# Cross-attention kernel on one core: start-up loads and splits reordered, last rounds and last normalisation redistributed

### What is the reference?

```python
def proj(t, W, b):
    t = t.transpose(0, 2, 1) @ W.T + b
    return t.reshape(N, nc, CHUNK, H, Dh)
...
scores = jnp.einsum('bnqhd,bnkhd->bnhqk', qh, kh) * scale
km = masks[:, 0, :].reshape(N, nc, CHUNK)
scores = scores + jnp.where(km[:, :, None, None, :] > 0, 0.0, NEG)
attn = jax.nn.softmax(scores, axis=-1)
out = jnp.einsum('bnhqk,bnkhd->bnqhd', attn, vh).reshape(N, T, C)
out = out @ W_out.T + b_out
out = out.transpose(0, 2, 1) * masks
...
out = _chunk_attn(q, k, v, masks, W_in, b_in, W_out, b_out) + x
mu = jnp.mean(out, axis=2, keepdims=True)
var = jnp.mean(jnp.square(out - mu), axis=2, keepdims=True)
return (out - mu) * jax.lax.rsqrt(var + EPS)
```

### What does the change do?

At the start the first context block is loaded first, ahead of the input weights, and the output weights come behind the second context block, with a semaphore of their own. The low part of the first block's second half is made by VectorE and no longer by GpSimd, and VectorE splits the input weights before the output weights. The small matmuls for the output bias move from the front of TensorE's program to behind the first block's query projections. In the rounds B < 0 GpSimd turns the mask into rows before the second low part of its round. In the rounds of B = 32 VectorE makes the low part of the attention ahead of the statistics. For the last batch five of the eight normalisation pieces stay on ScalarE, two go to VectorE and one to GpSimd, and the stores wait for the pieces that they need.

```diff
@@ -182,16 +186,13 @@
 
         @block.sync
         def _(sp):
-            sp.dma_start(w_raw, w_in_t.rearrange("(h p) n -> p h n", p=P)).then_inc(w_loaded, 16)
-            sp.dma_start(wo_raw, w_out_t.rearrange("(h p) n -> p h n", p=P)).then_inc(w_loaded, 16)
-            sp.dma_start(b_cols[:, :], b_in).then_inc(w_loaded, 16)
-            sp.dma_start(bo_cols[:, :], b_out).then_inc(w_loaded, 16)
-
 
             def load_ctx(n):
                 if not block_there(0, n):
                     return
-                wait(sp, ctx_lo_done, 2 * (n - BLOCKS + 1))
+                wait(sp, ctx_lo_done, 2 * (n - BLOCKS + 1) - 1)
+                if n == BLOCKS:
+                    sp.wait_ge(ctx_lo_first, 1)
                 sp.dma_start(ctx_raw[:, n % BLOCKS, :, :],
                              ctx_in[bass.ds(n // BLOCKS, 1), :, n % BLOCKS * BLOCK:(n % BLOCKS + 1) * BLOCK].rearrange(
                                  "b (f p) t -> p (b f) t", p=P)).then_inc(ctx_loaded[n % BLOCKS], 16)
@@ -217,7 +218,14 @@
                 if not block_there(0, n):
                     return
                 batch, j = n // BLOCKS, n % BLOCKS
-                sp.wait_ge(z_done, 2 * n + 2)
+                if batch < BATCHES - 1:
+                    sp.wait_ge(z_done, 2 * n + 2)
+                else:
+                    sp.wait_ge(z_done, 2 * BLOCKS * batch + (j + 1 if j < 3 else BLOCKS + 1))
+                    if j < 2:
+                        sp.wait_ge(z_vector, j + 1)
+                    elif j == 2:
+                        sp.wait_ge(z_gpsimd, 1)
                 sp.dma_start(out[bass.ds(batch, 1), :, j * BLOCK:(j + 1) * BLOCK].rearrange(
                     "b (f p) t -> p (b f) t", p=P), y[:, batch % 2, :, j, :]).then_inc(out_stored[batch % 2][j], 16)
 
@@ -247,10 +255,16 @@
                         sp.dma_start(prob_t[target, u % 2, a, :, :],
                                      squares[source, u % 2, b, :, :]).then_inc(moved[u], 16)
 
-            for n in range(BLOCKS):
-                load_ctx(n)
-                if n < 2:
-                    load_mask(n)
+            load_ctx(0)
+            sp.dma_start(w_raw, w_in_t.rearrange("(h p) n -> p h n", p=P)).then_inc(w_loaded, 16)
+            sp.dma_start(b_cols[:, :], b_in).then_inc(w_loaded, 16)
+            load_mask(0)
+            load_ctx(1)
+            sp.dma_start(wo_raw, w_out_t.rearrange("(h p) n -> p h n", p=P)).then_inc(wo_loaded, 16)
+            sp.dma_start(bo_cols[:, :], b_out).then_inc(wo_loaded, 16)
+            load_mask(1)
+            load_ctx(2)
+            load_ctx(3)
             for n in range(2):
                 load_x(n)
                 load_mask(n + 2)
@@ -277,12 +291,14 @@
 
         @block.tensor
         def _(pe):
-            pe.wait_ge(w_loaded, 64)
-            for f in range(HALVES):
-                for h in range(HALVES):
-                    last = pe.matmul(o_bank[:, 1, f:f + 1], wo_raw[:, h, f * P:(f + 1) * P],
-                                     b_cols[:, 4 + h:5 + h], start=(h == 0), stop=(h == 1))
-            last.then_inc(pe_const, 1)
+            def output_bias():
+                pe.wait_ge(w_loaded, 32)
+                pe.wait_ge(wo_loaded, 32)
+                for f in range(HALVES):
+                    for h in range(HALVES):
+                        last = pe.matmul(o_bank[:, 1, f:f + 1], wo_raw[:, h, f * P:(f + 1) * P],
+                                         b_cols[:, 4 + h:5 + h], start=(h == 0), stop=(h == 1))
+                last.then_inc(pe_const, 1)
 
             def project_qk(B, n, f, proj, col):
                 terms = [(w_hi, ctx_hi), (w_lo, ctx_hi), (w_hi, ctx_lo)]
@@ -303,7 +319,9 @@
                     return
                 if f == 0:
                     pe.wait_ge(ctx_hi_done, count(B, 2 * BLOCKS, 2 * (n + 1)))
-                    pe.wait_ge(ctx_lo_done, count(B, 2 * BLOCKS, 2 * (n + 1)))
+                    pe.wait_ge(ctx_lo_done, count(B, 2 * BLOCKS, 2 * (n + 1)) - 1)
+                    if BLOCKS * B + n == 0:
+                        pe.wait_ge(ctx_lo_first, 1)
                 if block_there(B, n - 1):
                     pe.wait_ge(v_f_done, count(B, 2 * BLOCKS, 2 * (n - 1) + f + 1))
                 project_qk(B, n, f, k_proj, C)
@@ -329,6 +347,8 @@
                 if not block_there(B, m):
                     return
                 if f == 0:
+                    if BLOCKS * B + m == 0:
+                        pe.wait_ge(dve_const, 5)
                     pe.wait_ge(o_hi_done, count(B, UNITS, UPB * (m + 1)))
                 if block_there(B, m + 3):
                     pe.wait_ge(q_f_done, count(B, 2 * BLOCKS, 2 * (m + 3) + f + 1))
@@ -378,6 +398,8 @@
                 pe.wait_ge(v_f_done, 2 * n + h + 1)
                 pe.wait_ge(v_moved[n % V_RING], 32 * (n // V_RING + 1))
 
+                if n == 0:
+                    pe.wait_ge(dve_const, 5)
                 if h == 0:
                     wait(pe, o_lo_done[1], n)
                 else:
@@ -394,7 +416,7 @@
                                              start=True, stop=True, skip_group_check=True)
                 last.then_inc(pv_done, 1)
 
-            pe.wait_ge(dve_const, 5)
+            pe.wait_ge(dve_const, 2)
             pe.wait_ge(pool_const, 2)
 
             def steps(B):
@@ -407,6 +429,8 @@
                         else:
                             project_k(B, j + 2, f)
                     probs_times_v(B, u - 2)
+                    if B < 0 and u == 6:
+                        output_bias()
                     for f in range(HALVES):
                         if h == 0:
                             project_v(B, j + 1, f)
@@ -488,6 +512,9 @@
                 if not block_there(0, n):
                     return
                 batch, j = n // BLOCKS, n % BLOCKS
+
+                if batch == BATCHES - 1 and f == 1 and j < 3:
+                    return
                 if j == 0 and f == 0:
                     act.wait_ge(rstd_done, batch + 1)
                     act.wait_ge(shift_done, batch + 1)
@@ -537,7 +564,8 @@
                 pool.tensor_tensor(part, part, slots(recip[:, u % 2, :]), ALU.mult).then_inc(norm_done, 1)
 
             def low_ctx(B, n, part):
-                if not block_there(B, n):
+
+                if not block_there(B, n) or (BLOCKS * B + n == 0 and part == 1):
                     return
                 pool.wait_ge(ctx_hi_done, count(B, 2 * BLOCKS, 2 * n + part + 1))
                 tokens = slice(part * UNIT, (part + 1) * UNIT)
@@ -567,6 +595,12 @@
                 pool.tensor_scalar(neg_rows[:, n % 2, :], mask_all[:, n % BLOCKS, :], 0.0, -BIG, ALU.is_le,
                                    ALU.mult).then_inc(neg_done, 1)
 
+            def normalise_last():
+
+                pool.wait_ge(shift_done, BATCHES)
+                part = y[:, (BATCHES - 1) % 2, 1, 2, :]
+                pool.tensor_scalar(part, part, rstd[:, 1:2], shift[:, 1:2], ALU.mult, ALU.add).then_inc(z_gpsimd, 1)
+
             def low_attention(B, u):
 
                 if not unit_there(B, u):
@@ -581,9 +615,14 @@
                     j, h = u // UPB, u % UPB
                     if u == 4:
                         reciprocal_std(B)
+                        if B == BATCHES:
+                            normalise_last()
                     if h == 0:
+                        if B < 0:
+                            masked_keys(B, j + 1)
                         low_ctx(B, j + 2, 1)
-                        masked_keys(B, j + 1)
+                        if B >= 0:
+                            masked_keys(B, j + 1)
                         low_attention(B, u - 2)
                     else:
                         add_residual(B, j - 2, 0)
@@ -595,11 +634,17 @@
 
         @block.vector
         def _(dve):
-            dve.wait_ge(w_loaded, 64)
+            dve.wait_ge(w_loaded, 32)
             dve.tensor_copy(w_hi[:, :, :], w_raw).then_inc(dve_const, 1)
+            dve.wait_ge(dve_const, 1)
+            dve.tensor_tensor(w_lo[:, :, :], w_raw, w_hi[:, :, :].bitcast(F32), ALU.subtract).then_inc(dve_const, 1)
+
+            dve.wait_ge(ctx_hi_done, 2)
+            dve.tensor_tensor(ctx_lo[:, 0, :, UNIT:BLOCK], ctx_raw[:, 0, :, UNIT:BLOCK],
+                              ctx_hi[:, 0, :, UNIT:BLOCK].bitcast(F32), ALU.subtract).then_inc(ctx_lo_first, 1)
+            dve.wait_ge(wo_loaded, 32)
             dve.tensor_copy(wo_hi[:, :, :], wo_raw).then_inc(dve_const, 1)
-            dve.wait_ge(dve_const, 2)
-            dve.tensor_tensor(w_lo[:, :, :], w_raw, w_hi[:, :, :].bitcast(F32), ALU.subtract).then_inc(dve_const, 1)
+            dve.wait_ge(dve_const, 3)
             dve.tensor_tensor(wo_lo[:, :, :], wo_raw, wo_hi[:, :, :].bitcast(F32), ALU.subtract).then_inc(dve_const, 1)
             dve.wait_ge(pe_const, 1)
             dve.tensor_tensor(b_final[:, :], o_bank[:, 1, 0:HALVES], bo_cols[:, :], ALU.add).then_inc(dve_const, 1)
@@ -681,6 +726,13 @@
```

(19 more changed lines are left out.)

### What did one profiled run look like?

The page is one execution under the profiler, slowest core; times in us unless marked ns, Lnnn a source line. Parts: engine busy times, 40 slices in busy tenths (PEclk is TensorE's granted clock), DMA queues, the critical chain, the costliest instruction groups (busy, mean ns, idle before and its releaser), DMA issues.

```text
span 2051.7 us, 95454 instructions
## 1 busy us (share of the span) xinstructions
PE 1999.4 (97%) x42504; PEld 1633.8 (80%) x42504; DVE 1682.0 (82%) x2053; ACT 1487.3 (72%) x2177; POOL 1560.4 (76%) x1062
## 2 busy tenths in 40 slices
PE   6999999999999999999999999999999999999994
PEld 5888888888888888888888888888788887887883
DVE  4788888888888888888888888888888887888884
ACT  4677777777777777777777777777777777776774
POOL 4777777787777777777778787777777777877773
PEclk9999999999999999999999999999999999999996
DMA  4456666556656556656555665556665556655554
GB/s 155 116 151 175 171 180 182 166 155 176 180 170 171 173 165 177 182 172 169 161 168 172 188 180 161 158 172 177 172 176 168 161 171 173 179 164 154 163 152 129
DMA packets 242904, 342.81 MB, mean 167 GB/s; under 512 B 28992, under 2 KB 94784, under 8 KB 242496
## 3 DMA queue, kind: packets, MB, share of 16 engines
q1 hardware_dynamic: 242496, 336.71, 57.0%
HBM read 168.82 MB, written 67.11 MB: 115 GB/s over the span
## 4 chain that ended last, share of the span: by engine, by line
PE 96%; issue 1%; POOL 1%; ACT 1%; DVE 0%; DMA 0%; SPq 0%; POOLq 0%; ACTq 0%; DVEq 0%
PE proj_bank L291 37%; PE proj_bank L323 19%; PE proj_bank L345 18%; PE o_bank L392 10%; PE score_bank L368 9%; PE score_bank L361 3%; POOL y L554 0%; DMA ctx_raw<-ctx 0%; POOL ctx_lo L544 0%; ACT y L495 0%; POOL neg_rows L567 0%; ACT ctx_hi L427 0%; POOL prob L537 0%; POOL o_lo L576 0%; ACT q_f L466 0%
## 5 line engine op out<-in xcount | busy, mean ns | idle before, releaser
L537 POOL TENSOR_TENSOR prob<-prob,recip 128x1024 f32<-128x1024 f32 x256 | 487.8, 1905 | 329.4 <-DVE recip L627 327.2
L612 DVE TENSOR_REDUCE row_max<-score_bank 128x16 f32<-128x1024 f32 x256 | 313.4, 1224 | 298.9 <-PE score_bank L368 297.9
L435 ACT ACTIVATE prob<-prob 128x1024 f32<-128x1024 f32 x256 | 271.5, 1060 | 283.1 <-DVE prob L616 283.1
L544 POOL TENSOR_TENSOR ctx_lo<-ctx_raw,ctx_hi 128x512 fp32r<-128x512 f32 x256 | 331.0, 1293 | 48.8 <-ACT ctx_hi L427 48.5
L291 PE MATMUL proj_bank<-ctx_hi,w_hi 128*128 128x512 f32 x1024 | 349.0, 422 | 5.7 <-POOL ctx_lo L544 4.3
L554 POOL TENSOR_TENSOR y<-y,x_raw 128x512 f32<-128x512 f32 x256 | 325.4, 1293 | 4.6 <-DVE y L655 4.6
L616 DVE TENSOR_TENSOR prob<-score_bank,row_max 128x1024 f32<-128x1024 f32 x256 | 313.4, 1224 | 8.8
L291 PE MATMUL proj_bank<-ctx_hi,w_lo 128*128 128x512 f32 x1024 | 320.6, 394 | 0.0
L291 PE MATMUL proj_bank<-ctx_lo,w_hi 128*128 128x512 f32 x1024 | 318.0, 392 | 0.0
L635 DVE STREAM_TRANSPOSE squares<-prob 128x1024 f32<-128x1024 f32 x256 | 315.8, 1234 | 2.0 <-POOL prob L537 2.0
L623 DVE TENSOR_REDUCE sums<-prob 128x16 f32<-128x1024 f32 x256 | 304.7, 1190 | 1.2 <-ACT prob L435 1.1
(11 more groups left out here) (44 smaller groups left out, 3781.9 us busy)
## 6 DMA issues: line engine op xcount, KB each, us to landing
ctx_raw<-ctx SPq DMA_DIRECT2D x128, 512.0 KB, 5.8
x_raw<-x SPq DMA_DIRECT2D x128, 512.0 KB, 4.6
prob_t<-squares SPq DMA_DIRECT2D x1024, 64.0 KB, 2.5
out<-y SPq DMA_DIRECT2D x128, 512.0 KB, 6.0
mask_all<-mask SPq DMA_DIRECT2D x128, 256.0 KB, 4.2
v_x<-v_f SPq DMA_DIRECT2D x256, 128.0 KB, 3.5
y<-w_in_t SPq DMA_DIRECT2D x1, 768.0 KB, 4.4
y<-w_out_t SPq DMA_DIRECT2D x1, 256.0 KB, 4.4
```

The costliest lines, as they stand in the source:

```text
L537: pool.tensor_tensor(part, part, slots(recip[:, u % 2, :]), ALU.mult).then_inc(norm_done, 1)
L544: pool.tensor_tensor(ctx_lo[:, n % 2, :, tokens], ctx_raw[:, n % BLOCKS, :, tokens], ctx_hi[:, n % 2, :, tokens].bitcast(F32), ALU.subtrac ...
L612: dve.tensor_reduce(row_max[:, :].rearrange("p (r c) -> p r c", c=CPU), rows, AX_X, ALU.max).then_inc(max_done, 1)
```

### How fast was the old version?

| | |
|---|---|
| time, median of 3 | 2059.18 us (2058.57 to 2062.14) |
| the profiled execution: its time / its span | 2053.5 us / 2051.7 us |
| mean granted TensorE clock | 0.991 of full |
| TensorE busy | 1999.4 us (97%) |
| VectorE busy | 1682.0 us (82%) |
| GpSimd busy | 1560.4 us (76%) |
| ScalarE busy | 1487.3 us (72%) |
| chain that ended last | TensorE 96%, issue 1%, GpSimd 1%, ScalarE 1% |

### Did it help?

New time over old: 0.9959, so close to no change.

The changed kernel took 2049.34 us (median of 6, 2048.03 to 2053.52); the kernel before, run beside it, took 2058.72 us (median of 6, 2055.40 to 2062.14). The ratio is 0.9959, with a 95% interval of 0.9946 to 0.9972; the quotient of the two medians is 0.9954.

What follows compares the result with a forecast made beforehand. The prediction took TensorE, busy 97% of the span, to bound the kernel. Head 3.4 us (2.6 + 1.7 - 0.9) plus tail 2.1 us gave 5.5 us off 2059.2, so 2053.7 us, range 2051.0 to 2057.2.

Steps and rivals of the forecast that it cites:

- passes through the TensorE-bound middle: Full pipeline between the ends: rounds stay as they are, and what is taken off the ends reaches the total whole.
- The first key projection: At the start: TensorE's first key projection begins at 9.9 us instead of 12.52 us, a gain of 2.6 us.
- the start of the weights' split: At the start, on VectorE: it begins at about the same 6.4 us, with 768 KB of weights behind 512 KB of context.
- The 1.70 us wait for the mask rows: At the start: this wait goes away, 1.7 us gained, because GpSimd makes the mask rows earlier.
- The bias matmuls: At the start: moved from in front of everything (1.86 us) to between projections, where they are charged 0.9 us.
- VectorE's low part of the context: At the start: the second half of the context's low part adds about 0.6 us before the first key projection.
- The first scores: End of the head: its terms, 2.6 + 1.7 - 0.9, were to give a gain of 3.4 us.
- The terms at the end: Last 20 us: TensorE's wait of 1.41 us and 0.7 us before the first store go, a tail gain of 2.1 us.
- TensorE's wait of 1.41 us for VectorE's low part: At the end: this wait goes, since VectorE's low part comes ahead of statistics that wait for GpSimd.
- one piece instead of two ahead of the first store: At the end: the first store needs one piece of 0.72 us on one engine instead of two, 0.7 us gained.
- Feeding the other stores faster: At the end: the remaining pieces gain nothing, as the four stores follow each other to the end however fast they are fed.
- The way to slower that was named: Whole pipeline: granted clock 0.005 lower from another starting phase costs 10 us, giving 2064 us; chance of slower 0.04.

Runs made afterwards that it cites:

- the whole change's second trace: Trace of the whole change run once more with no edit, beside the kernel before on one chip; median of its 12 executions 2047.12 us, ratio 0.9966.

### Why was the prediction right in direction and mechanism, and missed in level?

**The main cause.** The kernel became faster because TensorE starts its steady work earlier and ends sooner, and because what it gains at the two ends passes through the TensorE-bound middle. In six traces the start-up, up to the ninth unit's scores, is 3.3 us shorter with the new start, and the end, from the last unit's scores on, is 2.4 us shorter with the new end, 5.7 us together. The forecast sum was 5.5 us. In 12 executions of the whole change beside 35 of the kernel before the medians were 5.7 us apart (2047.12 and 2052.83 us). That both come to 5.7 is partly luck: the ratio of these executions, 0.9966 with an interval of 0.9952 to 0.9980, means 7.0 us, between 4.1 and 9.9 us. With the start changed alone the ratio was 0.9985 (0.9971 to 0.9999), with the end changed alone 0.9989 (0.9977 to 1.0001), so that the end's gain of itself isn't clear of the scatter; the product, 0.9974, lies within the whole change's interval.

**The step that failed: the level from which the sum was taken, and the scatter allowed around it.** The prediction subtracted 5.5 us from 2059.2 us, the median of three executions, and put a range of 6.2 us around it; 2049.34 us was measured, 1.7 us below that range. The level was not that firm. The profiled execution of the same kernel took 2053.5 us, and 35 later executions had a median of 2052.83 us and reached from 2047.38 to 2064.92 us. The changed kernel's first six gave 2049.34 us, its next twelve 2047.12 us. Against the later, larger series the first level was 5.9 us too high (2058.72 us in six executions beside the changed kernel) and the changed kernel's 2.2 us. So of the 9.4 us between the first two medians 5.7 us are the effect by the later medians, and the remaining 3.7 us are not traced to the change; their cause stays open. The intervals of the two ratios overlap (0.9946 to 0.9972 and 0.9952 to 0.9980). But all six first executions of the kernel before took 2055.40 us or more, and of the 35 later ones only four did; so that first series was slower as a whole, for a reason that no run here shows. How much single executions differ is seen in the middle of the program: in six of them the same work took from 1920.0 to 1925.6 us there.

**Is the remainder perhaps a real, faster rhythm?** The two first traces suggested it: before ran a block in 15.493 us (median), after in 15.473 us. The kernel with only its end changed, whose first 2000 us are those of the kernel before, ran at 15.473 us as well. So the earlier start doesn't bring the shorter period. Nor did a shorter period make the middle shorter: it took 1923.2 us with the new start (mean of four traces) and 1922.4 us with the old one (mean of two). Of the kernel before there is one trace, so whether it always runs at 15.493 us isn't known.

**What moves the middle is in part the clock.** Between 1300 and 1400 us the granted clock was 1.00 in the trace of before and 0.97 in that of after, between 1400 and 1500 us 1.00 and 0.98, between 1700 and 1800 us 0.98 and 1.00. With the start changed alone no such slice was below 1.00, and its middle is the shortest, 1920.0 us. The falls follow pauses of TensorE, in which it waits for nothing that the profile shows. In the kernel before it paused for 1.9 us from 1718.5 us, and from 1720 to 1724 us the granted clock was 0.57; in the kernel after it paused for 2.5 us from 1338.7 us, and from 1340 to 1347 us the clock was 0.51. All nine falls in the middle of the six traces come during such a pause, of 1.2 to 2.5 us, or within about 1 us of its end. But a pause of 1.9 us from 1467.1 us in the kernel before had no fall behind it. What makes the pauses, and why one brings a fall and the next does not, is open.

**The first key projection, forecast at 9.9 us, came at 10.88 us: the start of the weights' split was mis-sized.** It was put at 6.4 us, as if 512 KB of context ahead of 768 KB of weights cost no more than the output weights behind them had. It was 7.38 us. With the weights loaded first it was 5.49 us, so the context in front cost 1.89 us; at the 384 to 461 GB/s that the weights reach below, 512 KB would take 1.1 to 1.4 us, an estimate from those rates. The forecast's own terms also come to 9.7 us and not to the 9.9 us that it gives (6.4 + 0.96 + 1.76 + 0.6); the chain of waits has 0.16 us between its instructions, which makes up the rest. The rates of the DMA queues show how much slower the transfers were: 0.2 us slices of the first 8 us, kernel after,

```profile
GB/s 0 0 0 0 0 0 0 0 0 92 72 256 225 215 215 205 266 236 236 241 266 307 343 348 466 415 384 430 445 376 306 269 274 171 197 164 195 287 277 348
```

and the kernel with the weights ahead of the context:

```profile
GB/s 0 0 0 0 0 0 0 0 0 169 46 46 92 154 292 399 445 399 384 461 399 355 313 308 360 379 338 379 369 348 174 133 164 133 174 195 205 256 307 297
```

From 2.2 to 4.2 us, with the context in front, the transfers run at 205 to 266 GB/s; with the weights in front they run at 384 to 461 GB/s from 3.0 to 4.2 us. From 6 to 7 us the first runs at 171 to 306 GB/s and the second at 133 to 174 GB/s. Why the context's transfers are the slower ones isn't shown.

**The other terms at the start held.** The 1.70 us wait for the mask rows is gone (forecast 1.7). The bias matmuls cost 0.79 us between the projections (forecast 0.9), against 1.86 us in front of everything. VectorE's low part of the context added 0.61 us to the chain (forecast 0.6). The first scores came 2.34 us earlier (1.64 + 1.70 - 0.79 = 2.55, less 0.15 because the first 24 matmuls took 8.02 instead of 7.87 us, = 2.4), where 3.4 us was forecast. By the ninth unit the lead was 3.2 us in this pair of traces and 3.3 us in the means; that up to 1 us more appears there wasn't forecast, and its share of chance isn't separated. In the kernel before TensorE paused for 2.0 us at 45.8 us, amid the matmuls of a product of probabilities and values, and in the kernel after it did not, but with the start changed alone it paused for 1.5 us. That the start as a whole still came to 3.3 us beside the 3.4 us forecast, with its first term 1 us short, is partly luck.

**The terms at the end held, as far as one clock allows to say.** TensorE's wait of 1.41 us for VectorE's low part is gone. From the last high part of the attention to VectorE's last output piece it was 7.69 us before (2030.51 to 2038.20) and 5.94 us after (2030.99 to 2036.93), 1.75 us less, at nearly the same granted clock in both, 0.56 and 0.54. From the statistics' shift to the end it was 9.2 us before (2042.45 to 2051.7) and 8.5 us after (2041.19 to 2049.7), 0.7 us less, as forecast: one piece instead of two ahead of the first store. Feeding the other stores faster gave nothing: their four issues took 3.19 instead of 4.60 us, but from the first of them to the end it was 7.5 us before and 7.4 us after (2044.25 to 2051.7 and 2042.28 to 2049.7). Over the whole end, from the last unit's scores on, the new end took 42.7 us where the old one took 45.2 and 45.5 us at the same granted clock of 0.68, 2.7 us less against 2.1 us forecast; at a clock of 0.52, in the changed kernel's first trace, it was 43.7 us. So the mean of 2.4 us compares unlike clocks. GB/s in 0.3 us slices, from 2038 us on, kernel after:

```profile
GB/s 0 0 0 0 0 0 0 0 0 0 0 0 0 0 0 0 0 266 410 341 396 369 396 355 375 369 410 355 362 403 382 376 403 369 389 266 0 0 0 0
```

The four stores move 2.1 MB at 341 to 410 GB/s without a gap, which takes about 5.5 us. The kernel before had the same plateau, at 321 to 403 GB/s.

**The way to slower that was named,** a clock lower by 0.005 in a pipeline started in another phase, did not come about: the mean granted clock was 0.987 to 0.992 in the six first executions of the changed kernel, and 0.986 to 0.993 in 35 of the kernel before. In the two profiled executions it was 0.991 before and 0.987 after. Such a spread is there without any change.

### What carries over to other kernels?

In a kernel that one engine bounds for 97% of its time, read the ends from the timeline; what is taken off there reached the total within its scatter (5.5 us forecast; 5.7 us in 12 executions beside 35, 9.4 us in the first six beside six). When the expected change is a quarter of a per cent, three executions don't give the level: put the spread between the profiled and the timed executions into the range, or measure both kernels side by side many times. At a cold start, move first what the longest chain of splits needs, and take its landing time from the rate that those very transfers reach; here the weights ahead of the context began the first projection 0.5 us earlier still. At the end, engines added to the last elementwise work helped only up to the first store.

### What did the hardware show beyond that?

**VectorE's low part took twice as long beside GpSimd's.** VectorE's low part of the context, 128 x 512, took 0.68 us with GpSimd idle and 1.41 us when it began while GpSimd's own low part (8.41 to 9.67 us) was running; it ended 0.55 us after GpSimd's, which took 1.26 us with VectorE beside it and without. The cast of the output weights took 0.42 us before and 1.40 us after, where it overlaps a GpSimd instruction that began at 11.20 us. The Trainium skill, page "SBUF — State Buffer", section "Who interferes with whom", says that a VectorE instruction with two SBUF inputs contends with a GpSimd instruction that reads SBUF, and that the loser waits until the other has finished. The first pair of numbers agrees; the cast has one input, and no run here shows what held it up.

**An earlier first matmul isn't wholly an earlier end of the first projections.** Two matmuls took 1.05 us at first and 0.62 us later, and such pairs started 0.85 us and then 0.46 us apart. With the weights first TensorE began at 10.37 us and needed 8.33 us for its 24 matmuls, in the whole change's second trace it began at 11.00 us and needed 7.72 us: both were done at 18.7 us. With the start changed alone the same 24 took 7.19 us. The chain of waits of those three kernels, in that order:

```profile
10.37 8.33 PE proj_bank L307 x24
```

```profile
11.00 7.72 PE proj_bank L307 x24
```

```profile
10.96 7.19 PE proj_bank L307 x24
```

The granted clock column reads 1.00 over this stretch, the level of 2.4 GHz; but the first matmuls' own pace is about half the later one (0.85 against 0.46 us), as at 1.2 GHz. The Trainium skill, page "TensorE: Matmul & The Clock Gate", section "What's actually happening", says that TensorE's default state is the throttled one, which activity releases, and that the number of slow matmuls at the start differs from run to run of one kernel. The traces agree: the same code at the start took 7.19, 7.72 and 8.02 us.
